# Spectral evaluation: where the products and the rounding of the angles are computed

## The chip, the cores and the metric

The kernel runs on one core of a Trainium2 chip. The metric is device time in microseconds (us) for one execution of the whole program, lower is better. The engines are named as the profile names them: PE is TensorE (matmuls; PEld is its weight load), DVE is VectorE, ACT is ScalarE, SP is the engine that issues the transfers.

## The reference, cut to what matters

Four layers in a row work on eight images of 32 channels with 256 by 256 points; each adds its output to its input. Two of them are convolutions and normalisations, one is a network of small bases over windows, one compares each point with its neighbours. The change lies in the second layer, a Laplace neural operator, and there in its last lines, which evaluate the sum over the poles on the grid:

```
wp1 = wp1r + 1j * wp1i
wp2 = wp2r + 1j * wp2i
...
e1 = jnp.exp(wp1[:, :, :, None] * zy[None, None, None, :])
e2 = jnp.exp(wp2[:, :, :, None] * zx[None, None, None, :])
tmp = jnp.einsum('abpq,bipz->abqiz', res1, e1)
x1 = jnp.real(jnp.einsum('abqiz,biqx->aizx', tmp, e2))
return x1 / (Sx * Sy)
```

The exponential of a complex number is a growth, exp(re · z), times the cosine and the sine of an angle, im · z. The angles reach beyond the interval from -pi to pi, so the kernel first subtracts the nearest whole number of turns.

## The kernel before, in words

The program is a chain of stages with a barrier between them. The stage that the change touches is `evaluate_residues`: it walks over the 32 output channels, and for each channel i it

- prepares the angles (`prepare`, on DVE): `ang` = z · w for the two grids (two instructions over 256 columns, L1342), the number of whole turns rounded by adding and subtracting the constant `ROUND` (L1345 and L1347), three steps that subtract the turns times a part of 2 pi (L1350), a clamp (L1352) and the absolute value (L1355);
- takes the growth, the sine and the cosine (`growth` and `waves_of`, on ACT: L1307, L1312, L1313), which need two function tables that take turns;
- multiplies growth by cosine and sine (`combine`, on DVE, L1363 to L1366) into `e1` and `e2`; `e1` then goes through memory (`put` and `copy`, issued by SP) into the layout `e1_all`;
- multiplies by the coefficients (`modes`, on PE, L1407: one half of the images per call, so two calls per channel); ACT copies each result from `t_ps` to `tmp` (`keep`, L1321, two copies per call);
- forms the eight output images (`image`, on PE, L1422 and L1423) in four banks of `o_ps`; DVE adds each to the input (`add`, L1375) and measures it (L1378), SP stores it.

Each engine runs its own list of these steps in a fixed order that `staged` writes out: a step with a number `ahead` works that many channels ahead of the images. On PE one channel is: images 0 and 1, `modes(1)`, images 2 to 5, `modes(0)` of the next channel, images 6 and 7. On DVE: the add of image 0, `prepare` two channels ahead, the adds of images 1 to 4, `combine`, the adds of images 5 to 7. On ACT: `keep(1)`, growth and waves two channels ahead, `keep(0)` of the next channel. PE may start image n only when DVE has done the add of image n-4, as there are four banks. The first two rounds of four channels are written out, the rest is a loop of four channels per pass.

A step waits on counters:

```
wait_past(pe, summed, n - 3)
...
act.wait_ge(t_ready, n + 1)
wait_past(act, o_ready, GROUP * (n - 1))
```

Of the kernel before, what the change touches and what calls it, by code (L numbers as in the profile page):

```python
# [25 lines left out]
ALU = mybir.AluOpType  # L26
ACT = mybir.ActivationFunctionType

P = 128
QUAD = 32  # L30
IMAGES, CH, ROWS, COLS = 8, 32, 256, 256
# [54 lines left out]
def wait_past(eng, sem, value):  # L86

    if not isinstance(value, int) or value > 0:
        eng.wait_ge(sem, value)
# [1118 lines left out]
def evaluate_residues(net, source, coef, target, stats):  # L1208
# [3 lines left out]
    DEEP = 4  # L1212
    SETS = IMAGES // GROUP
    BLOCK = KP // GROUP
    with ExitStack() as local:
        w = net.sb(local, "w", [P, 2, 2, CH])
        z = net.sb(local, "z", [P, 2, COLS])
        grow, ang, turns, sine, cosine = (net.sb(local, k, [P, 2, COLS]) for k in ("grow", "ang", "turns", "sin", "cos"))
        e1, e2 = net.sb(local, "e1", [P, 2, 2, COLS]), net.sb(local, "e2", [P, DEEP, 2, COLS])
        e1_all = net.sb(local, "e1_all", [P, 2, GROUP, COLS])  # L1220
        by_image = net.sb(local, "by_image", [P, 2, IMAGES // 2, GROUP, BLOCK])
# [4 lines left out]
        t_ps, o_ps = net.ps(local, "t_ps", [P, GROUP, BANK]), net.ps(local, "o_ps", [P, GROUP, BANK])  # L1226
        consts, angles, sines, grown, waves, t_ready, t_kept, o_ready, summed, turned = (net.sem(local, k) for k in (
            "consts", "angles", "sines", "grown", "waves", "t_ready", "t_kept", "o_ready", "summed", "turned"))
        signed = net.sem(local, "signed")
        loaded = [net.sem(local, f"loaded{j}") for j in range(2)]  # L1230
        stored = [net.sem(local, f"stored{j}") for j in range(2)]
        put_done = [net.sem(local, f"put_done{j}") for j in range(2)]
# [8 lines left out]

        def staged(*steps):

            stages = []
            for j in range(DEEP):
                for ahead, step in steps:
                    own = (j + ahead - 2) % DEEP
                    lag = (1 if j + ahead < 2 else 0)
                    stages.append((lag, lambda t, own=own, step=step: step(t, own)))
            return stages  # L1250

# [46 lines left out]
        @block.scalar  # L1298
        def _(act):
            s = nc.scalar  # L1300
            act.wait_ge(consts, 48)

            def growth(t, j):
                i = DEEP * t + j
                wait_past(act, waves, i)
                for n in range(2):
                    last = s.activation(grow[:, n, :], z[:, n, :], ACT.Exp, scale=w[:, n, 0, bass.ds(i, 1)])  # L1307
                last.then_inc(grown, 1)

            def waves_of(t, j):  # L1310
                act.wait_ge(angles, DEEP * t + j + 1)
                s.activation(sine[:], ang[:], ACT.Sin)  # L1312
                s.activation(cosine[:], turns[:], ACT.Sin, bias=half_pi[:, 0:1], scale=-1.0).then_inc(sines, 1)  # L1313

            def keep(group):
                def step(t, j):
                    n = SETS * (DEEP * t + j) + group
                    act.wait_ge(t_ready, n + 1)
                    wait_past(act, o_ready, GROUP * (n - 1))
                    for h in range(2):  # L1320
                        s.copy(tmp[:, group, 2 * h:2 * h + 2].rearrange("p a z n -> p (a z n)"),  # L1321
                               t_ps[:, 2 * h:2 * h + 2].rearrange("p a n -> p (a n)")).then_inc(t_kept, 1)
                return step
            pipeline(act, ROUNDS, staged((0, keep(1)), (2, growth), (2, waves_of), (1, keep(0))))

        @block.vector
        def _(dve):
            v = nc.vector
            v.memset(half_pi[:], 0.5 * np.pi)
            v.drain()  # L1330
            dve.wait_ge(turned, 16 * 2 * GROUP * GROUP)
            for r in range(2):
                sines_of = by_image[quad(2 * r + 1), 0]
                last = v.tensor_scalar(sines_of, sines_of, -1.0, None, ALU.mult)
            last.then_inc(signed, 1)
            dve.wait_ge(consts, 48)

            def prepare(t, j):
                i = DEEP * t + j
                wait_past(dve, sines, i)  # L1340
                for n in range(2):
                    v.tensor_scalar(ang[:, n, :], z[:, n, :], w[:, n, 1, bass.ds(i, 1)], None, ALU.mult)  # L1342
                v.drain()

                v.tensor_scalar(turns[:], ang[:], float(1 / (2 * np.pi)), ROUND, ALU.mult, ALU.add)  # L1345
                v.drain()
                v.tensor_scalar(turns[:], turns[:], ROUND, None, ALU.subtract)  # L1347
                for c in (TWO_PI_1, TWO_PI_2, TWO_PI_3):
                    v.drain()
                    v.scalar_tensor_tensor(ang[:], turns[:], -c, ang[:], ALU.mult, ALU.add)  # L1350
                v.drain()
                v.tensor_scalar(ang[:], ang[:], PI_BELOW, -PI_BELOW, ALU.min, ALU.max)  # L1352
                v.drain()

                v.scalar_tensor_tensor(turns[:], ang[:], -1.0, ang[:], ALU.mult, ALU.max).then_inc(angles, 1)  # L1355

            def combine(t, j):
                i = DEEP * t + j
                dve.wait_ge(sines, i + 1)
                dve.wait_ge(grown, i + 1)  # L1360
                wait_past(dve, copied[j % 2], COPIES * turn(t, j))
                wait_past(dve, o_ready, IMAGES * (i - 3))
                v.tensor_tensor(e1[:, j % 2, 0, :], grow[:, 0, :], cosine[:, 0, :], ALU.mult)  # L1363
                v.tensor_tensor(e1[:, j % 2, 1, :], grow[:, 0, :], sine[:, 0, :], ALU.mult)
                v.tensor_tensor(e2[:, j, 0, :], grow[:, 1, :], cosine[:, 1, :], ALU.mult)
                v.scalar_tensor_tensor(e2[:, j, 1, :], grow[:, 1, :], -1.0, sine[:, 1, :], ALU.mult, ALU.mult).then_inc(waves, 1)  # L1366

            def add(images):
                def step(t, j):
                    if images[0] == 0:  # L1370
                        dve.wait_ge(loaded[j % 2], 16 * IMAGES * (turn(t, j) + 1))
                        wait_past(dve, stored[j % 2], 16 * IMAGES * turn(t, j))
                    for a in images:
                        dve.wait_ge(o_ready, IMAGES * (DEEP * t + j) + a + 1)
                        v.scalar_tensor_tensor(xout[:, j % 2, a, :], o_ps[:, a % GROUP, :], 1.0 / (SUB * SUB), xin[:, j % 2, a, :],  # L1375
                                               ALU.mult, ALU.add).then_inc(summed, 1)
                        v.drain()
                        v.bn_stats(part[:, 6 * a:6 * a + 6], xout[:, j % 2, a, :])  # L1378
                    if images[-1] == IMAGES - 1:
                        v.drain()  # L1380
                        v.tensor_copy(stats[:, DEEP * t + j, :], part[:])
                        v.drain()
                return step
            pipeline(dve, ROUNDS, staged((0, add(range(0, 1))), (2, prepare), (0, add(range(1, 5))), (2, combine),
                                         (0, add(range(5, IMAGES)))))

# [1074 lines left out]
```

## Time and profile before

| | |
|---|---|
| median of 3 runs | 11226.11 us (11213.15 to 11228.06) |
| the profiled execution's own time | 11203.29 us |
| its span in the trace | 11201.4 us |
| `evaluate_residues` in the trace | from about 3738 to 4368 us |
| busy share over the span: PE, DVE, ACT | 80%, 82%, 75% |
| busy share from 3800 to 4330 us: PE, DVE, ACT | 99.6%, 90.0%, 46.9% |

The busy shares of the whole span are averages over stages with different limits. What the change can do is read from the stage that it touches, some 630 of the 11201 us.

### The profile page before, as it was taken

What the parts mean: (1) busy time and instruction counts of PE and PEld (TensorE: products, weight loads), DVE (VectorE), ACT (ScalarE), POOL (GpSimd) and SP (SyncE); (2) the same over time, 40 slices, a digit from 0 to 9 for tenths busy, and PEclk for the clock granted to TensorE, in tenths of its full rate; (3) what the DMA queues carried; (4) which work ended last, traced back from release to release, by engine and by line L of the source; (5) the groups of instructions that cost most, each with busy time, mean ns of one, the idle gap of its engine ahead of it and who ended that gap; (6) DMA issues with size and microseconds to landing.
All of it is one profiled execution on the core that took longest, in us unless ns stands there. A gap on an engine that the chain in (4) does not pass through costs nothing. (4 is left out here: it accounts for less than half of the span.)

```text
span 11201.4 us, 370739 instructions
## 1 busy us (share of the span) xinstructions
PE 8922.2 (80%) x158370; PEld 4410.3 (39%) x158370; DVE 9185.2 (82%) x10651; ACT 8405.5 (75%) x5579; POOL 0.2 (0%) x4
## 2 busy tenths in 40 slices
PE   0899879995666796788888888888888888888788
PEld 0333333333444675333333333333333333333354
DVE  6677756666776686899898989898999998989788
ACT  0555555555553443999999999999999999999798
POOL 0000000000000000000000000000000000000000
PEclk9999989997878998999999999999999999999899
DMA  7999789995663685555555555555555555555576
GB/s 284 250 256 256 220 235 264 264 247 228 270 243 107 192 274 181 100 106 106 102 105 103 105 104 104 104 104 104 104 104 104 104 106 103 105 103 97 150 212 201
DMA packets 1196360, 1823.06 MB, mean 163 GB/s; under 512 B 135200, under 2 KB 956448, under 8 KB 1124768
## 3 DMA queue, kind: packets, MB, share of 16 engines
q1 hardware_dynamic: 1195040, 1803.15, 64.0%
q8 instruction: 1110, 18.19, 0.7%
q14 instruction: 210, 1.72, 0.1%
HBM read 717.88 MB, written 411.04 MB: 101 GB/s over the span
## 5 line engine op out<-in xcount | busy, mean ns | idle before, releaser
L1968 DVE SCALAR_TENSOR_TENSOR grown_ex<-ratio,ex 128x2048 f32<-128x2048 f32 x1024 | 2330.5, 2286 | 281.2 <-issue 204.4
L2101 PE MATMUL out<-ex,kan_basis 32*32 32x512 f32 x32768 | 1426.6, 649 | 630.7 <-DVE z L1950 375.1
L1846 ACT ACTIVATE ex<-ex 128x2048 f32<-128x2048 f32 x1024 | 1925.4, 1898 | 4.1
L2101 PE MATMUL out<-grown_ex,kan_basis 32*32 32x512 f32 x32768 | 1593.8, 641 | 66.2 <-DVE grown_ex L1968 48.7
L556 PE MATMUL conv<-uc,w 128*32 128x512 f32 x12288 | 1445.8, 597 | 16.0 <-DMA uc<-u 15.8
L1842 ACT ACTIVATE ex<-kin,offset 128x2048 f32<-128x2048 f32 x512 | 1013.7, 1991 | 69.2 <-PE out L2101 62.4
L463 ACT ACTIVATE v<-conv,cb 128x512 f32<-128x512 f32 x512 | 351.7, 687 | 919.6 <-PE conv L556 538.2
L2101 PEld LDWEIGHTS out<-grown_ex,kan_basis 32*32 32x32 f32 x32768 | 540.5, 107 | 733.0 <-issue 644.0
L2101 PEld LDWEIGHTS out<-ex,kan_basis 32*32 32x32 f32 x32768 | 392.3, 106 | 1087.9 <-issue 1019.9
L556 PEld LDWEIGHTS conv<-uc,w 128*32 128x32 f32 x12288 | 461.8, 109 | 753.7 <-issue 646.8
L2240 DVE TENSOR_TENSOR d<-xt 128x2313 f32<-128x2313 f32 (+2 forms) x256 | 621.1, 2494 | 80.8 <-PE acc L2294 80.5
L2294 PE MATMUL acc<-d,weights 32*32 32x512 f32 x16384 | 626.8, 602 | 68.0 <-issue 62.7
L2262 ACT ACTIVATE d<-d,steep 128x2313 f32<-128x2313 f32 (+2 forms) x256 | 534.0, 2159 | 35.7 <-DVE d L2240 35.7
L1842 ACT ACTIVATE ex<-z,offset 128x2048 f32<-128x2048 f32 x256 | 504.1, 1993 | 31.1 <-DVE z L1934 28.1
L660 DVE TENSOR_TENSOR u<-xn,spread 128x512 f32<-128x512 f32 (+2 forms) x320 | 379.3, 1218 | 162.5 <-PE spread L521 162.3
L2063 PE MATMUL norm<-rstd,c_sel 32*128 32x128 f32 x10240 | 381.6, 285 | 163.9 <-DVE rstd L130 72.7
L1842 ACT ACTIVATE ex<-y,offset 128x2048 f32<-128x2048 f32 x256 | 509.4, 1990 | 0.0
L2053 PE MATMUL norm<-sq,c_kan_ones 128*32 128x128 f32 x10240 | 356.1, 279 | 182.7 <-DVE kin L1934 90.4
L2063 PEld LDWEIGHTS norm<-rstd,c_sel 32*128 32x128 f32 x10240 | 321.9, 188 | 443.3 <-DVE q L1920 229.7
L2097 PE MATMUL out<-ku,kan_silu 128*128 128x512 f32 x1024 | 473.6, 605 | 0.0
L2053 PEld LDWEIGHTS norm<-sq,c_kan_ones 128*32 128x32 f32 x10240 | 266.4, 111 | 482.9 <-DVE kin L1934 147.2
L2294 PEld LDWEIGHTS acc<-d,weights 32*32 32x32 f32 x16384 | 327.3, 103 | 313.6 <-issue 198.9
(282 smaller groups left out, 16045.8 us busy)
## 6 DMA issues: line engine op xcount, KB each, us to landing
uc<-u SPq DMA_DIRECT2D x2048, 129.0 KB, 3.3
xt<-in_x SPq DMA_DIRECT2D x128, 1024.0 KB, 7.0
t<-v SPq DMA_DIRECT2D x128, 1024.0 KB, 6.4
back_k<-ku SPq DMA_DIRECT2D x1024, 128.0 KB
xt<-in_x SPq DMA_DIRECT2D x32, 2048.0 KB, 7.5
xt<-t SPq DMA_DIRECT2D x64, 1024.0 KB, 6.6
tt<-t SPq DMA_DIRECT2D x64, 1024.0 KB, 10.6
x<-x SPq DMA_DIRECT2D x64, 1024.0 KB, 4.9
```

The costliest lines, as they stand in the source:

```text
L556: last = m.matmul(conv[QUAD * b:QUAD * b + QUAD, k % 2, :], w_sb[:, o, d, :], uc[:, h, b, 2 * p:2 * p + 2, d:d + COLS], start=(d == 0), st ...
L660: return v.tensor_tensor(inside(u[:, h, first_row:first_row + rows, 1:COLS + 1]), inside(xn[:, h, at].rearrange("p (r w) -> p r w", w=COLS ...
L1842: a.activation(ex[:, j], norm_out(kind, h), ACT.Square, bias=k["offset"][:, kind - 1, 2 * j:2 * j + 1]).then_inc(args, 1)
L1846: a.activation(ex[:, j], ex[:, j], ACT.Exp, scale=-1.0).then_inc(exps, 1)
L1968: v.scalar_tensor_tensor(grown_ex[:, j % 2], ratio[:], LARGEST, ex[:, j], ALU.min, ALU.mult).then_inc(grown, 1)
L2053: last = m.matmul(norm[rows(quarter), 0, 0:P], k["c_kan_ones"][:, 0 if kind in (K1, K2) else 1, i, :], sq[:, block_:block_ + P], start=(i ...
L2063: last = m.matmul(norm[:, quarter, P * i:P * i + P], k["c_sel4"][rows(quarter), i, :], y[rows(quarter), :], start=(i == 0), stop=(i == GRO ...
L2097: m.matmul(out[:, i, :], k["kan_silu"][:, kind - 1, :], silu_of(kind, h)[:, cols(i)], start=False, stop=False)
L2101: last = m.matmul(out[rows(i), g, :], k["kan_basis"][rows(g), kind - 1, n, :], base[rows(g), cols(i)], start=(n == 0), stop=(n == BASES - ...
L2240: v.tensor_tensor(d[:, h, n, rows, columns], there, xt[:, parity, h, rows, columns], ALU.subtract).then_inc(diff_ready, 1)
L2262: a.activation(t, t, ACT.Tanh, scale=steep[:, h:h + 1]).then_inc(tanh_ready, 1)
L2294: last = m.matmul(acc[quad(k), h, g, :], weights[quad(g), n, :], source_tile[quad(g), row + 2 * k:row + 2 * k + 2, column:column + COLS], ...
```

## The change

ACT gets a new step `multiply`, which works one channel further ahead than the other steps. It makes the two products (into a new tile `raw`) and the rounded number of turns (into a new tile `whole`, with the constants ROUND and -ROUND as a column each), as four instructions with the function Identity. DVE's `prepare` waits for them, and its first step in 2 pi reads `raw` and `whole`; the clamp and the absolute value stay. `staged` now takes the largest `ahead` of its steps in place of the fixed 2. At the start of the stage ACT also waits for `signed`, which DVE raises once the coefficients have come and their signs are turned, since the new constants are set ahead of that.

```
-        signed = net.sem(local, "signed")
+        signed, multiplied, whole_turns, rounder = (net.sem(local, k) for k in ("signed", "multiplied", "whole_turns", "rounder"))
...
             act.wait_ge(consts, 48)
+            act.wait_ge(signed, 1)
...
+            def multiply(t, j):
+                i = DEEP * t + j
+                wait_past(act, angles, i)
+                for n in range(2):
+                    last = s.activation(raw[:, n, :], z[:, n, :], ACT.Identity, scale=w[:, n, 1, bass.ds(i, 1)])
+                last.then_inc(multiplied, 1)
+                act.wait_ge(multiplied, i + 1)
+                s.activation(whole[:], raw[:], ACT.Identity, scale=float(1 / (2 * np.pi)), bias=rounding[:, 0:1]).then_inc(rounder, 1)
+                act.wait_ge(rounder, i + 1)
+                s.activation(whole[:], whole[:], ACT.Identity, bias=rounding[:, 1:2]).then_inc(whole_turns, 1)
...
-            pipeline(act, ROUNDS, staged((0, keep(1)), (2, growth), (2, waves_of), (1, keep(0))))
+            pipeline(act, ROUNDS, staged((0, keep(1)), (2, growth), (2, waves_of), (3, multiply), (1, keep(0))))
...
                 wait_past(dve, sines, i)
-                for n in range(2):
-                    v.tensor_scalar(ang[:, n, :], z[:, n, :], w[:, n, 1, bass.ds(i, 1)], None, ALU.mult)
-                v.drain()
-
-                v.tensor_scalar(turns[:], ang[:], float(1 / (2 * np.pi)), ROUND, ALU.mult, ALU.add)
-                v.drain()
-                v.tensor_scalar(turns[:], turns[:], ROUND, None, ALU.subtract)
-                for c in (TWO_PI_1, TWO_PI_2, TWO_PI_3):
+                dve.wait_ge(whole_turns, i + 1)
+                v.scalar_tensor_tensor(ang[:], whole[:], -TWO_PI_1, raw[:], ALU.mult, ALU.add)
+                for c in (TWO_PI_2, TWO_PI_3):
                     v.drain()
-                    v.scalar_tensor_tensor(ang[:], turns[:], -c, ang[:], ALU.mult, ALU.add)
+                    v.scalar_tensor_tensor(ang[:], whole[:], -c, ang[:], ALU.mult, ALU.add)
```

The line numbers of the changed kernel differ by up to 15 from those of before; the steps are the same. ACT's list for one channel in the steady part, from the table load of `growth` to the copies of `keep`, was this:

```order
L1307 ACT_TABLE_LOAD
L1307 ACTIVATE grow<-z,w 128x256 x2
L1312 ACT_TABLE_LOAD
L1312 ACTIVATE sin<-ang 128x512
L1313 ACTIVATE cos<-turns,half_pi 128x512
L1321 COPY tmp<-t_ps 128x1024 x4
```

In the changed kernel the same stretch of ACT's list reads:

```order
L1311 ACT_TABLE_LOAD
L1311 ACTIVATE grow<-z,w 128x256 x2
L1327 ACT_TABLE_LOAD
L1327 ACTIVATE sin<-ang 128x512
L1328 ACTIVATE cos<-turns,half_pi 128x512
L1318 ACTIVATE raw<-z,w 128x256 x2
L1321 ACTIVATE whole<-raw,rounding 128x512
L1323 ACTIVATE whole<-whole,rounding 128x512
L1336 COPY tmp<-t_ps 128x1024 x4
```

Four instructions stand between the cosine and the copies of `keep(0)`, and the number of table loads is the same, two per channel.

DVE's list for one channel of before, from the add of image 0 to the add of image 1, with `prepare` between them:

```order
L1375 SCALAR_TENSOR_TENSOR xout<-o_ps,xin 128x512
L1378 BN_STATS part<-xout 128x6
L1342 TENSOR_SCALAR ang<-z,w 128x256 x2
L1345 TENSOR_SCALAR turns<-ang 128x512
L1347 TENSOR_SCALAR turns<-turns 128x512
L1350 SCALAR_TENSOR_TENSOR ang<-turns,ang 128x512 x3
L1352 TENSOR_SCALAR ang<-ang 128x512
L1355 SCALAR_TENSOR_TENSOR turns<-ang 128x512
L1375 SCALAR_TENSOR_TENSOR xout<-o_ps,xin 128x512
```

The same piece of DVE's list in the changed kernel:

```order
L1387 SCALAR_TENSOR_TENSOR xout<-o_ps,xin 128x512
L1390 BN_STATS part<-xout 128x6
L1359 SCALAR_TENSOR_TENSOR ang<-whole,raw 128x512
L1362 SCALAR_TENSOR_TENSOR ang<-whole,ang 128x512 x2
L1364 TENSOR_SCALAR ang<-ang 128x512
L1367 SCALAR_TENSOR_TENSOR turns<-ang 128x512
L1387 SCALAR_TENSOR_TENSOR xout<-o_ps,xin 128x512
```

The four TENSOR_SCALAR instructions at the head of `prepare` are gone; nothing else on DVE is in another place.

At the head of the stage ACT began with the growth of channel 0:

```order
L1307 ACTIVATE grow<-z,w 128x256 x2
L1312 ACT_TABLE_LOAD
L1312 ACTIVATE sin<-ang 128x512
L1313 ACTIVATE cos<-turns,half_pi 128x512
L1307 ACT_TABLE_LOAD
```

In the changed kernel ACT begins there with `multiply` of channel 0, and that of channel 1 follows the first cosine:

```order
L1318 ACTIVATE raw<-z,w 128x256 x2
L1321 ACTIVATE whole<-raw,rounding 128x512
L1323 ACTIVATE whole<-whole,rounding 128x512
L1311 ACTIVATE grow<-z,w 128x256 x2
L1327 ACT_TABLE_LOAD
L1327 ACTIVATE sin<-ang 128x512
L1328 ACTIVATE cos<-turns,half_pi 128x512
L1318 ACTIVATE raw<-z,w 128x256 x2
```

The first growth and the first table load of the sine moved behind `multiply`, and so behind ACT's new wait for `signed`.

## Rows read from the trace of the kernel before

**Rows 1.** The page: span, and the busy time of each engine.

```profile
span 11201.4 us, 370739 instructions
PE 8922.2 (80%) x158370; PEld 4410.3 (39%) x158370; DVE 9185.2 (82%) x10651; ACT 8405.5 (75%) x5579; POOL 0.2 (0%) x4
```

**Rows 2.** Windows view: stretch, its length, busy us by engine, granted clock, DMA share, GB/s.

```profile
3800.00:4330.00 530.00, 527.65 (x5571) 424.89 (x5571) 476.92 (x869) 248.54 (x290) 0.00 (x0) 1.00 0.81 273
```

**Rows 3.** Waits from 3800 to 4330: who for whom, us, times, longest.

```profile
ACT tmp L1321 <- PE t_ps L1407: 279.4, 58, 7.2
PEld o_ps L1422 <- DVE xout L1375: 10.6, 23, 0.9
DVE xout L1375 <- PE o_ps L1423: 8.1, 17, 0.9
```

**Rows 4.** Timeline of PE in the stage: start us, us, instruction, [idle before <-releaser].

```profile
3786.65 1.96 PE L1407 MATMUL t_ps<-e_all,by_image 64*32 64x256 f32 x64
...
3930.65 1.96 PE L1407 MATMUL t_ps<-e_all,by_image 64*32 64x256 f32 x64
...
4048.26 0.71 PE L1422 MATMUL o_ps<-e,tmp 128*128 128x256 f32 x2 [0.45 <-DVE xout L1375]
...
4050.20 1.96 PE L1407 MATMUL t_ps<-e_all,by_image 64*32 64x256 f32 x64
...
4059.20 1.96 PE L1407 MATMUL t_ps<-e_all,by_image 64*32 64x256 f32 x64
...
4068.47 1.96 PE L1407 MATMUL t_ps<-e_all,by_image 64*32 64x256 f32 x64
...
4073.92 0.59 PE L1422 MATMUL o_ps<-e,tmp 128*128 128x256 f32 x2
...
4334.27 1.96 PE L1407 MATMUL t_ps<-e_all,by_image 64*32 64x256 f32 x64
...
4352.27 1.96 PE L1407 MATMUL t_ps<-e_all,by_image 64*32 64x256 f32 x64
```

**Rows 5.** Timeline of DVE: two adds of image 0 one loop pass apart, and `prepare`.

```profile
3967.57 0.69 DVE L1375 SCALAR_TENSOR_TENSOR xout<-o_ps,xin 128x512 f32<-128x512 f32 x1 [0.85 <-PE o_ps L1423]
...
4041.03 0.69 DVE L1375 SCALAR_TENSOR_TENSOR xout<-o_ps,xin 128x512 f32<-128x512 f32 x1 [0.81 <-PE o_ps L1423]
...
4042.42 0.60 DVE L1342 TENSOR_SCALAR ang<-z,w 128x256 f32<-128x256 f32 x2
4043.10 0.43 DVE L1345 TENSOR_SCALAR turns<-ang 128x512 f32<-128x512 f32 x1
...
4044.12 2.22 DVE L1350 SCALAR_TENSOR_TENSOR ang<-turns,ang 128x512 f32<-128x512 f32 x3
...
4047.53 0.68 DVE L1375 SCALAR_TENSOR_TENSOR xout<-o_ps,xin 128x512 f32<-128x512 f32 x1
```

**Rows 6.** Timeline of ACT in one channel.

```profile
4063.28 1.28 ACT L1307 ACT_TABLE_LOAD   x1
4064.58 0.91 ACT L1307 ACTIVATE grow<-z,w 128x256 f32<-128x256 f32 x2
...
4067.34 0.71 ACT L1313 ACTIVATE cos<-turns,half_pi 128x512 f32<-128x512 f32 x1
4070.61 1.93 ACT L1321 COPY tmp<-t_ps 128x1024 f32<-128x1024 f32 x2 [2.56 <-PE t_ps L1407]
```

**Rows 7.** The page's groups: Identity with a bias column, in another stage.

```profile
L463 ACT ACTIVATE v<-conv,cb 128x512 f32<-128x512 f32 x512 | 351.7, 687 | 919.6 <-PE conv L556 538.2
```

**Rows 8.** Timelines of DVE, ACT and PE at the start of the stage.

```profile
3760.99 0.85 DVE L1334 TENSOR_SCALAR by_image<-by_image 32x512 f32<-32x512 f32 x2 [23.16 <-DMA by_image<-coef]
...
3763.57 2.22 DVE L1350 SCALAR_TENSOR_TENSOR ang<-turns,ang 128x512 f32<-128x512 f32 x3
...
3766.38 0.69 DVE L1355 SCALAR_TENSOR_TENSOR turns<-ang 128x512 f32<-128x512 f32 x1
...
3767.10 0.63 ACT L1312 ACTIVATE sin<-ang 128x512 f32<-128x512 f32 x1 [23.12 <-DVE turns L1355]
...
3776.09 3.67 PE L1407 MATMUL t_ps<-e_all,by_image 64*32 64x256 f32 x64 [45.57 <-DMA e_all<-e_bounced]
```

More of the change, by code:

```diff
@@ L1218, in evaluate_residues @@
         grow, ang, turns, sine, cosine = (net.sb(local, k, [P, 2, COLS]) for k in ("grow", "ang", "turns", "sin", "cos"))
+        raw, whole = net.sb(local, "raw", [P, 2, COLS]), net.sb(local, "whole", [P, 2, COLS])
+        rounding = net.sb(local, "rounding", [P, 2])
         e1, e2 = net.sb(local, "e1", [P, 2, 2, COLS]), net.sb(local, "e2", [P, DEEP, 2, COLS])
@@ L1242, in staged @@
         def staged(*steps):
+            most = max(ahead for ahead, _ in steps)
             stages = []
@@ L1246, in staged @@
                 for ahead, step in steps:
-                    own = (j + ahead - 2) % DEEP
-                    lag = (1 if j + ahead < 2 else 0)
+                    own = (j + ahead - most) % DEEP
+                    lag = (1 if j + ahead < most else 0)
                     stages.append((lag, lambda t, own=own, step=step: step(t, own)))
@@ L1329, in _ @@
             v.memset(half_pi[:], 0.5 * np.pi)
+            v.memset(rounding[:, 0:1], ROUND)
+            v.memset(rounding[:, 1:2], -ROUND)
             v.drain()
```

## The prediction, made before the changed kernel was run

> **What bounds the kernel now.** I began at the page, only to see its limits. No engine is busy all of the time [rows 1], and these shares mix stages that have nothing to do with the change. All of the changed instructions lie in one stage, so the next view is the windows view of that stage's steady part, 3800 to 4330 us. There PE is busy for 527.65 of 530 us at a granted clock of 1.00, DVE for 476.92 and ACT for 248.54 [rows 2]. The reader is to see that PE has almost nothing left to give back, and that ACT is idle for half of the stretch. DVE's 90% hides the short gaps between dependent instructions, which are not counted as busy, so it says little by itself.
>
> The waits of the same stretch name what PE waits for: the add of an image on DVE, 23 times, 10.6 us on the weight-load side [rows 3]. Part of each of these is the ordinary gap that stands ahead of a matmul anyway, so I take the size of the loss from elsewhere, from PE's timeline. The two `modes` calls of a channel cut it into halves of equal work, each one `modes` and four images. The first half that I use starts at 3786.65 and the last `modes` starts at 4352.27, with 62 halves between them. From 3786.65 to 3930.65 lie sixteen halves of 144.00 / 16 = 9.00 us. From 4334.27 to 4352.27, where DVE has no `prepare` left to do, the two halves take 9.00 each as well. And inside the loop the half from 4050.20 to 4059.20 takes 9.00, while the next one, to 4068.47, takes 9.27 [rows 4]. So 9.00 is PE's own pace, met with all loads and stores running, and only the half in which PE must wait for DVE is longer. The total loss of PE over the stage is 565.62 - 62 x 9.00 = **7.62 us**.
>
> Where it comes from is seen on DVE. One pass of the loop, four channels, takes 4041.03 - 3967.57 = 73.46 us there, 18.37 per channel, against 18.00 for PE [rows 4, 5]. The idle 0.8 us at the head of a pass is put down to PE, but PE had left image 0 long before; it is DVE's own turn of the loop. So in the loop DVE sets the pace, by 0.37 us per channel. The place where PE feels it is image 5, which needs the add of image 1, and that add stands behind `prepare`: the add starts at 4047.53, and image 5 at 4048.26 after a wait [rows 4, 5].
>
> **The change, part by part.** (1) *DVE loses four instructions per channel.* From the start of the products, 4042.42, to that of the first step in 2 pi, 4044.12, pass 1.70 us, gaps included [rows 5]. That is what DVE gives up; the three steps, the clamp and the absolute value keep their shapes. One wait is new. I allow it 0 to 0.27 us, a third of the 0.8 us idle ahead of an add, where several waits and the turn of the loop lie together. DVE then needs 18.37 - 1.70 = 16.67 us per channel, 16.9 at the upper bound, 1.1 or more below PE's 18.00. The add of image 1 comes 1.70 us earlier and image 5 no longer waits. What is late next is nothing on DVE's side: it will wait for PE, some 1.3 us per channel. So of 1.70 x 32 = 54 us taken off DVE, only the 7.62 us that PE lost can come back. That is the ceiling of the gain in the steady part, and I take all of it; the floor is 0.
>
> (2) *ACT gains four instructions per channel.* The trace has no Identity on these tiles. The two products are like the two growths, 0.91 us for the pair. The two roundings have a bias column, like the cosine, 0.71, and an Identity of the same width takes 687 ns in another stage [rows 6, 7]. With three waits on its own results, each between 0.03 us (the absolute value ends at 3767.07, the sine starts at 3767.10 [rows 8]) and the same 0.27, `multiply` takes 0.91 + 2 x 0.71 + 0.1 to 0.8 = 2.4 to 3.1 us; I take **2.45**, nearer the cheap end, as the first row is a real hand-over of one result between two engines. It needs no table load of its own: the new list has two per channel, as before.
>
> Does it lie beside other work? Behind it on ACT's queue is `keep(0)`, and PE waits for that. In the channel shown the cosine ends at 4068.05 and the copies start at 4070.61, after 2.56 us of idle time [rows 6]. With PE at 9.00 per half the gap shrinks by 0.27 to 2.29. So `multiply` makes the first copy late by about 0.2 us, at the worst 0.8. Today that copy ends at about 4071.6, half of the pair of 1.93, and PE needs it for image 0 of the next channel at 4073.92, 2.3 us later [rows 4, 6]. The delay is covered; without this cover it would cost 0.2 x 31 = 6 us. `keep(1)` waits for PE by some 7 us (`keep` waits 279.4 us in 58 times, at the longest 7.2 [rows 3]) and is not touched. The wait of `multiply` for the angles of the channel before is met already, since the sine ahead of it waits for the same count. And DVE needs `whole` only at the next `prepare`, some 6 us after `multiply` has ended.
>
> [...] The trace has 0.43 us for a rounding on DVE and 0.71 for the like shape on ACT [rows 5, 6], so the moved work gets dearer, 2.45 in place of 1.70 us. [...] If the whole difference stood on the path, it would be 0.75 x 32 = 24 us to the bad; by the rows above it stands in an idle gap, so it isn't in my sum.
>
> (3) *The start of the stage.* This part is serial: signs, angles, sine and cosine, `combine`, the way of `e1` through memory, the first `modes` at 3776.09 [rows 8]. The signs end at 3761.84. Now ACT starts there with `multiply`, to 3764.29, and `prepare` follows with what it keeps, 3763.57 to 3767.07 = 3.50, to 3767.8. The growth (0.91) and the table load of the sine (1.28, taken like that of the growth), which were done earlier, now run beside `prepare`: 2.19 under 3.50, hidden. So the sine starts at 3767.8 in place of 3767.10, **0.7 us later**, and all that follows moves with it. The bounds are 0 and 3: 2.45 without any saving on DVE, rounded up for waits. The second channel's chain, where `multiply` follows the first cosine, ends about as before and has the time of the transfer as cover. SP's list is unchanged: its stores follow the adds, and the way of `e1` begins after `combine`, neither of which gets later against PE. The longer program and two tiles more I cost at nothing; they lie in code and memory that nothing waits for.
>
> The sum against the profiled execution's own time is 11203.29 - 7.62 + 0.7 = 11196.4, a gain of 6.9 us or 0.06%. The runs shown have their median 22.8 us above that execution, so I put the difference on the median: 11226.11 - 6.9 = **11219.2 us**. About 0.2%, some 22 us, is what a measurement of this kernel can tell from no change, so I forecast a real gain that can't be told from none by the time.
>
> **The rivals.** *VectorE's work was hidden anyway, or its new wait eats the saving.* Then the halves stay as they are and only the start counts: +0.7, 11226.8. For it: DVE's gaps in the loop are partly register work and not instructions. Against it: a quarter of the saving, 0.37 of 1.70 us, is enough to free PE.
>
> *ScalarE becomes the late one (the other side).* The place is `keep(0)` behind `multiply`. It decides from the point where `multiply` takes more than the gap and the cover together, 2.29 + 2.3 = 4.6 us; beyond that each microsecond costs 31 us over the stage. At 6 us, two and a half times my price, the time is 11226.1 - 6.9 + 43 = 11262. For it: a rounding costs ACT more than DVE, and no row shows what a wait of ACT on its own result costs. Against it: half of ACT is idle, and the rows give 3.1 at most. [...]
>
> *The 9.00 us of a half is itself a shared limit that the change relieves*, say if DVE's accesses to the banks slow down PE's. At DVE's new 16.7 per channel the stage would gain 32 x 1.3 = 42 us more: 11178. Against it stand the last halves, where DVE has no `prepare`, and which take 9.00 too.
>
> **How the numbers follow.** My forecast, a gain of 4 to 9 us, has 0.85; nothing gained or a few microseconds lost 0.07; ScalarE late by enough to see 0.04; the larger gain 0.04. Only the last two leave the band of 0.2%, so faster has 0.04, the same 0.92, slower 0.04. For the range I take the runs' own spread, 13 us below their median and 2 above, around my 11219: 11203 at the low end, which is the lowest run less the full gain and a little. At the high end 11232: the first rival's time and the upper bound of the start, 3 us more, and 3 us of the spread.
>
> **What would show it.** All halves from the second `modes` to the last at 9.00, 558.0 us in place of 565.6; no wait of PE for the adds; DVE's waits for PE in the steady part up from 8.1 to some 40 us; ACT's busy time there up by 29 x 2.35 = 68 to about 317 us; the idle time ahead of `keep(0)` gone; the first `modes` 0.7 us later after the signs. The prediction is wrong if a wait of PE for `tmp` appears at image 0, if halves of other than 9.00 remain, or if a stage outside of this one has moved by more than these few microseconds.

## The result, and the profile after

The changed kernel takes **11187.71 us** (median of 9 runs, 11176.99 to 11197.17) against 11222.74 us for the kernel before in the same series: a ratio of **0.9971, 95% interval [0.9961, 0.9981]**, a gain of 35 us or 0.29%. That is more than the 0.2% that a measurement can tell, and it lies 15 us below the low end of the predicted range. The profiled execution took 11176.99 us, its span is 11175.2 us, 26.2 us shorter than before [rows 1].

The page after, with the line of the instruction queue and the group that will matter (columns as in [rows 1, 7]; q14 is a queue for instructions; moving VectorE's code by eight places takes its packets from 210 to 71, as the experiments below show):

```profile
span 11175.2 us, 370660 instructions
PE 8893.0 (80%) x158370; PEld 4403.9 (39%) x158370; DVE 9143.3 (82%) x10525; ACT 8477.4 (76%) x5707; POOL 0.2 (0%) x4
...
q14 instruction: 210, 1.72, 0.1%
...
L1980 DVE SCALAR_TENSOR_TENSOR grown_ex<-ratio,ex 128x2048 f32<-128x2048 f32 x1024 | 2330.7, 2286 | 240.8 <-issue 105.2
```

**The stage that was changed did what was forecast.** The windows view of the same 530 us as [rows 2]:

```profile
3800.00:4330.00 530.00, 530.00 (x5640) 433.21 (x5640) 448.15 (x766) 313.29 (x405) 0.00 (x0) 1.00 0.82 279
```

PE is busy all of the time, at the same granted clock of 1.00, the higher of the two levels in the trace's clock records, 1.00 and 0.50. The waits of that stretch, which answer to [rows 3]:

```profile
ACT tmp L1336 <- PE t_ps L1419: 207.3, 30, 7.2
DVE xout L1387 <- PE o_ps L1435: 36.5, 64, 1.3
```

PE's wait for the adds is gone from the list, and now VectorE waits for PE, 36.5 us in place of 8.1. PE's timeline, the second `modes`, one in the loop and the last one, as in [rows 4]:

```profile
3789.13 1.96 PE L1419 MATMUL t_ps<-e_all,by_image 64*32 64x256 f32 x64
...
4059.13 1.96 PE L1419 MATMUL t_ps<-e_all,by_image 64*32 64x256 f32 x64
4068.13 1.96 PE L1419 MATMUL t_ps<-e_all,by_image 64*32 64x256 f32 x64
...
4347.13 1.96 PE L1419 MATMUL t_ps<-e_all,by_image 64*32 64x256 f32 x64
```

From the second `modes` to the last there are 558.00 us, 62 halves of 9.00; the pair that took 9.27 before takes 9.00. ACT in one channel, as in [rows 6]:

```profile
3797.19 0.71 ACT L1328 ACTIVATE cos<-turns,half_pi 128x512 f32<-128x512 f32 x1
3797.80 0.89 ACT L1318 ACTIVATE raw<-z,w 128x256 f32<-128x256 f32 x2
3798.73 0.72 ACT L1321 ACTIVATE whole<-raw,rounding 128x512 f32<-128x512 f32 x1
3799.48 0.72 ACT L1323 ACTIVATE whole<-whole,rounding 128x512 f32<-128x512 f32 x1
3800.20 1.93 ACT L1336 COPY tmp<-t_ps 128x1024 f32<-128x1024 f32 x2
```

`multiply` takes 3800.20 - 3797.80 = 2.40 us and the copies of `keep(0)` follow at once: the idle time ahead of them is used up.

**Where the other 20 us came from.** VectorE sets a constant at the head of the stage and another behind it; the time between them is a measure of the stage. The timeline of before, these two rows and the first and last instruction of the third layer, the network over windows:

```profile
3737.77 0.06 DVE L1329 MEMSET half_pi<- 128x1 f32 x1 [0.90 <-PEq L168]
...
4369.02 0.17 DVE L1468 MEMSET ones<- 128x128 f32 x1 [2.46 <-PEq L168]
...
4401.35 0.17 DVE L1551 TENSOR_SCALAR one_more<-scale_of_image 128x8 f32<-128x8 f32 x1 [15.23 <-DMA scale_of_image<-scale]
...
10472.19 0.69 DVE L2224 COPY xt<-mean 128x10 f32<-128x10 f32 x8
```

The same four of after:

```profile
3741.20 0.06 DVE L1344 MEMSET half_pi<- 128x1 f32 x1 [0.90 <-PEq L168]
...
4363.90 0.17 DVE L1480 MEMSET ones<- 128x128 f32 x1 [2.47 <-PEq L168]
...
4396.52 0.17 DVE L1563 TENSOR_SCALAR one_more<-scale_of_image 128x8 f32<-128x8 f32 x1 [15.51 <-DMA scale_of_image<-scale]
...
10438.06 0.69 DVE L2236 COPY xt<-mean 128x10 f32<-128x10 f32 x8
```

The evaluation went from 631.25 to 622.70 us, -8.5. The window stage, in which no line was changed, went from 6070.8 to 6041.5 us, **-29.3**. Ahead of the evaluation 3.4 us were lost; the last stage, which compares each point with its neighbours, took 729.2 and 737.2 us. In the traces of all the runs below it takes 729 to 740 us with the code of before (four, mean 734.2) and 734 to 752 with the new code (nine, mean 740.0); more of that in what stays open.

In the window stage VectorE runs a loop of 29 passes of about 186 us each, with 28 turns between them. At a turn stand a copy to `stats` and then the first product `grown_ex` of the next pass. VectorE's timeline at one such turn, before:

```profile
5563.94 0.18 DVE L1959 COPY stats<-part 128x24 f32 x1 [0.26 <-issue]
5571.41 2.29 DVE L1968 SCALAR_TENSOR_TENSOR grown_ex<-ratio,ex 128x2048 f32<-128x2048 f32 x1 [7.30 <-issue]
```

And after:

```profile
5551.54 0.18 DVE L1971 COPY stats<-part 128x24 f32 x1 [0.26 <-issue]
5556.32 2.29 DVE L1980 SCALAR_TENSOR_TENSOR grown_ex<-ratio,ex 128x2048 f32<-128x2048 f32 x1 [4.60 <-PE out L2113]
```

VectorE stands still at each turn: 5.85 us in the mean before (4.88 to 7.36), 4.80 after (4.54 to 5.02). 28 x 1.05 = 29.4 us, the whole of what the window stage gained. The releaser named on the second row, a result of PE, is only the one that came last. The page of before has the same group as the last row of after above; the 204.4 us in which it waited for nothing that the profile shows became 105.2:

```profile
L1968 DVE SCALAR_TENSOR_TENSOR grown_ex<-ratio,ex 128x2048 f32<-128x2048 f32 x1024 | 2330.5, 2286 | 281.2 <-issue 204.4
```

VectorE's program is shared by all stages. The change took 82 instructions out of the part ahead of this loop (the multiplications of the steps that are written out, with the drains between them), so the loop of 352 instructions, unchanged itself, now begins at place 3386 of that program in place of 3468. That the place of the code is the cause was the theory; the rivals were ScalarE's program, which grew by 59 instructions, the new split of work, and chance.

### The profile page after: what moved, and what is told of

It is laid out like the page before. It is cut to its first block and busy times, and to the rows that moved or that the text cites. A ratio compares the mean times of both kernels' runs of the same rounds, so it can differ in the third digit from the quotient of the medians.

```text
span 11175.2 us, 370660 instructions
## 1 busy us (share of the span) xinstructions
PE 8893.0 (80%) x158370; PEld 4403.9 (39%) x158370; DVE 9143.3 (82%) x10525; ACT 8477.4 (76%) x5707; POOL 0.2 (0%) x4
## 3 DMA queue, kind: packets, MB, share of 16 engines
q14 instruction: 210, 1.72, 0.1%
## 5 line engine op out<-in xcount | busy, mean ns | idle before, releaser
L1980 DVE SCALAR_TENSOR_TENSOR grown_ex<-ratio,ex 128x2048 f32<-128x2048 f32 x1024 | 2330.7, 2286 | 240.8 <-issue 105.2
```

What stands on the lines that cost most here:

```text
L1980: v.scalar_tensor_tensor(grown_ex[:, j % 2], ratio[:], LARGEST, ex[:, j], ALU.min, ALU.mult).then_inc(grown, 1)
```

## The experiments

An empty instruction below is a `drain` at the head of the window stage, ahead of the loop. It computes nothing; it moves the loop, and the code behind it, to a later place in the program. In the trace of the first run below the 82 of them take 3.73 us, from 4381.84 to 4385.57, and VectorE has its next work only at 4396.30. All runs are compared with the kernel before on the same chip.

**Undo the move alone.** The changed kernel with 82 empty instructions of VectorE; the loop begins at 3468 again:

```
+            for _ in range(82):
+                v.drain()
```

> The changed kernel with 82 drains on VectorE in an idle stretch ahead of the window stage, so that VectorE's code from there on lies where it lay before; ScalarE's stays as in the changed kernel. Theory A (the unforeseen part comes from where VectorE's loop of the window stage lies in its instruction stream, through the fetch at the loop's branch): the idle time at the branch returns from 4.8 to about 5.9 us with three 8 KB fetches per pass, the window stage from 6042 to about 6071 us, the time to some 29 us above the changed kernel, ratio to before about 0.999. Rival B (ScalarE's code place, or the stage's other timing): nothing moves, ratio stays near 0.997.

Measured: 11206.04 us, ratio 1.0003 [0.9994, 1.0012]. The window stage is back at 6065.7 us, the mean pause at 5.75 us. The evaluation stays at 623.6 us. The new split of work and ScalarE's longer program are still in this kernel, so neither of them made the window stage shorter, and the gain that can be measured goes with the place of VectorE's code. The fetches that the expectation speaks of are the packets of q14, 8192 bytes each. From one turn to the next there are five of them, here and in the kernel before; three stand near the turn, in this run 0.67, 2.73 and 8.55 us after the loop's branch in the mean, and VectorE's first instruction behind the branch at 4.97. The 8 us of the evaluation don't show in the total; the last stage took 743.3 us in that execution.

**Make the move alone.** The kernel before, without the change, with 46 empty instructions; 3468 + 46 = 3514 is 128 places behind 3386. What 128 places mean to the fetches is shown with the trace of this run, below.

```
+            for _ in range(46):
+                v.drain()
```

> The kernel before with 46 drains on VectorE in the same idle stretch: 46 forward is the same place as 82 back in blocks of 128 instructions (8 KB at 64 B). Nothing else changes. Theory A: idle time at the branch 4.8 us, window stage about 6042 us, a gain of some 29 us, ratio about 0.9974, with the evaluation stage untouched. Rival B: no change, ratio 1.000.

Measured: 11186.71 us, ratio 0.9984 [0.9975, 0.9993]; window stage 6033.0 us, mean pause 4.78 us, evaluation 629.7 us. The old code gains 18 us by this alone, where the change gained 35 (and 26 when it was run again, below). The expected 0.9974 lies just outside the interval.

That 46 forward is the same place as 82 back is seen in the records of the packets and of VectorE's instructions, in which drains, register instructions and branches stand too, so that each has its place in the program. In the changed kernel, with the loop at 3386, the last three of the five packets of a pass start when VectorE has come to the places 3435, 3566 and 3694, here to 3563, 3694 and 3822 (each within one place in all 28 passes): 128 later, all three. So with a packet of 8192 bytes to 128 instructions there are 64 B to one.

**The rival on ScalarE's program.** The kernel before with 57 empty instructions of ScalarE:

```
+        @block.scalar
+        def _(act):
+            for _ in range(57):
+                nc.scalar.drain()
```

> The kernel before with 57 drains on ScalarE (and its branch) in the same idle stretch, so that ScalarE's code of the window stage lies where it lies in the changed kernel; VectorE's stays. Theory A: no change, ratio 1.000, idle time at VectorE's branch 5.9 us. Rival B in its form with ScalarE's place: about 0.9974.

Measured: 11204.75 us, ratio 1.0003 [0.9993, 1.0012]; mean pause 5.78 us. ScalarE's program is not the cause.

**Half of the change.** Only the products move to ScalarE, the rounding stays on VectorE; 34 empty instructions keep the loop at 3468:

```
-                act.wait_ge(multiplied, i + 1)
-                s.activation(whole[:], raw[:], ACT.Identity, scale=float(1 / (2 * np.pi)), bias=rounding[:, 0:1]).then_inc(rounder, 1)
...
+                v.tensor_scalar(whole[:], raw[:], float(1 / (2 * np.pi)), ROUND, ALU.mult, ALU.add)
+                v.drain()
+                v.tensor_scalar(whole[:], whole[:], ROUND, None, ALU.subtract)
```

> Only the two products are moved to ScalarE, the rounding stays on VectorE; 34 drains keep VectorE's window loop at its place of before. VectorE gives up some 0.7 us per channel in place of 1.70. By the halves of the evaluation stage a quarter of the saving is enough: all halves 9.00 us, 558.0 from the second to the last, evaluation stage 7 to 9 us shorter, window stage as before, ratio about 0.9993. If the whole saving were needed, halves of over 9.00 remain.

Measured: 11203.34 us, ratio 1.0000 [0.9991, 1.0009]. The halves take 558.00 us, all of them 9.00, and the evaluation 622.2: the products alone free PE, as a saving of some 0.4 us per channel was to be enough. With the pause at 5.96 us the total is that of before.

**The changed kernel again,** as a base for the runs that follow.

> The changed kernel once more, beside the next three on one chip. Theory A: idle time at VectorE's branch 4.8 us, two 8 KB fetches there, window stage about 6042 us, evaluation stage about 623 us, ratio 0.996 to 0.998.

Measured: 11176.59 us, ratio 0.9978 [0.9969, 0.9987]; mean pause 4.78 us. Two packets start near the turn, 2.29 and 7.71 us after the branch in the mean.

**Find the edge.** The changed kernel with 74 and with 92 empty instructions, so that the loop begins at 3460 and at 3478, 8 ahead of the place of before and 10 behind it.

What the two expectations call the sharper theory can be read against the same records of the kernel before. In all of its 28 passes packets start at 3572 or 3573 and at 3689 or 3690. The next starts 0.42 to 0.86 us after the branch, which is at 3819 (0.64 in the mean), and a second one 2.83 us after it in the mean. With the loop at 3386, where the branch is at 3737, no packet starts between 3694 and the branch, and only one stands in the pause, 2.31 us after the branch. So some 128 places apart a packet starts as VectorE comes to a place, the last time just ahead of the end of the loop at 3468, and the packet that the branch waits for starts 0.52 us later there. What a packet holds the trace doesn't tell: that the second is the one of the branch's target is read from the order alone.

> The changed kernel with 74 drains, so that VectorE's window loop ends 8 instructions earlier than in the kernel before. Theory A in its sharper form (the loop's end lies just behind the edge of a block of 128 instructions, entering the block starts a fetch of the one after it, and the fetch of the branch's target stands behind that one): the edge isn't entered, idle time 4.8 us, two fetches, window stage about 6040 us, ratio about that of the changed kernel. If instead nearness to the edge is enough, or the whole neighbourhood is bad: 5.8 us as with 82.

> The changed kernel with 92 drains: VectorE's window loop ends 10 instructions later than in the kernel before. Theory A, sharper form: the block is entered some instructions and microseconds ahead of the branch, so its fetch of the next block is done or further along by then: idle time between 4.8 and 5.8 us, nearer 4.8, still three fetches near the branch. Rival: 5.8 us or more.

Measured with 92: 11151.76 us, ratio 0.9956 [0.9941, 0.9972], window stage 6020.4 us, and a mean pause of 4.88 us, as expected. The three packets near the turn are there as well: the first starts 4.06 us before the copy has ended, at place 3820, the other two 2.33 and 7.88 us after the branch. Measured with 74: **11061.02 us, ratio 0.9878 [0.9863, 0.9894]**, window stage 5930.8 us, and no turn with a pause of over 0.78 us. This was not expected: the pause did not grow smaller, it went away. The page of that run:

```profile
q14 instruction: 71, 0.58, 0.0%
...
L1982 DVE SCALAR_TENSOR_TENSOR grown_ex<-ratio,ex 128x2048 f32<-128x2048 f32 x1024 | 2331.2, 2287 | 174.2 <-issue 74.4
```

Of 210 packets on q14 there are 71 left. In the window stage the kernel before has 160, this run 20. From turn to turn the kernel before has five packets in each of 28 passes, this run none in any. In the runs that stall, one packet starts near the tenth instruction of the loop, and those further on start at these places:

| loop at | branch at | places at which the further packets start |
|---|---|---|
| 3386 | 3737 | 3434 to 3435, 3566, 3694 |
| 3468 | 3819 | 3572 to 3573, 3689 to 3690, 3819 |
| 3478 | 3829 | 3563 to 3573, 3688, 3820 |
| 3514 | 3865 | 3562 to 3563, 3694, 3822 |

The loops begin at four places, and still the packets start near the same few, at or up to 13 places behind 3432, 3560, 3688 and 3816. Those lie 128 apart. That gives a new theory, for the next runs to decide: these are the edges of blocks, a loop of 352 that touches three blocks is not fetched again (the run at 3460 has no packet in 28 passes), and one that touches a fourth is fetched anew in each pass (140 packets in 28) and waits for that at the turn. The rival was that the place at 3460 is a special one.

**Test it at three more places.** The changed kernel with 64 empty instructions (3450); the kernel before, without the change, with 110 (3578); the changed kernel with 38 (3424).

> The changed kernel with 64 empty instructions of VectorE ahead of its window loop, which then begins at 3450 of its program, ten places earlier than in the run with 74, whose window stage lost its stall. If what counts is how many blocks of 128 instructions the loop of 352 touches (three stay held, four are fetched anew in every pass), this place also touches three: VectorE's idle time at the branch under 1 us a pass, some 20 fetches in the stage instead of 161, a window stage of about 5931 us, and in all about 11060 us, ratio about 0.988. If the place with 74 was special through its edge alone, the stall of about 4.8 us a pass is back and the time is that of the changed kernel, about 11180 us, ratio about 0.997.

> The kernel before, without the change, with 110 empty instructions of VectorE ahead of its window loop, which then begins at 3578, at the same distance from a block's edge as in the run of the changed kernel with 64. If the place alone does it: idle time at the branch under 1 us a pass, some 20 fetches, a window stage of about 5931 us, evaluation 630 us as in the kernel before, and in all about 11068 us, some 7 us above the changed kernel with 64 by the evaluation stage. If the stall goes only where the products and the rounding have moved to ScalarE, it stays at about 4.8 us a pass, about 11187 us, ratio about 0.998.

> The changed kernel with 38 empty instructions of VectorE ahead of its window loop, which then begins at 3424. If blocks count, the loop here touches a fourth one: the stall is back at about 4.8 us a pass, with about 161 fetches in the stage, a window stage of about 6040 us, and in all about 11180 us, ratio about 0.997. If it is merely the number of empty instructions ahead, or a place earlier in the program than some bound, that frees the loop, this run is about 11060 us like the ones with 64 and 74.

Measured with 64: **11058.93 us, ratio 0.9873 [0.9857, 0.9890]**, 20 packets, window stage 5921.2 us. The same turn as above, in its timeline:

```profile
5537.66 0.18 DVE L1973 COPY stats<-part 128x24 f32 x1 [0.26 <-issue]
5538.60 2.29 DVE L1982 SCALAR_TENSOR_TENSOR grown_ex<-ratio,ex 128x2048 f32<-128x2048 f32 x1 [0.76 <-issue]
```

Measured for the kernel before with 110: 11070.82 us, ratio 0.9880 [0.9864, 0.9897], 20 packets, window stage 5923.7 us, evaluation 631.4 us. So a shift of code without the change gains four times what the change gained.

Measured with 38: 11230.51 us, ratio 1.0022 [1.0013, 1.0032]. The pause is back, 4.78 us in the mean, with 160 packets; that much was expected. But the window stage took 6091.8 us, 50 us more than that of the changed kernel, and the total was missed by as much. Its waits from 4800 to 10200 us (who for whom, us, times, longest) hold one that no other kernel has:

```profile
DVE t L120 <- issue: 56.3, 29, 2.7
```

The timeline of VectorE at one turn shows the place:

```profile
5188.51 0.18 DVE L1973 COPY stats<-part 128x24 f32 x1 [0.26 <-issue]
5193.39 2.29 DVE L1982 SCALAR_TENSOR_TENSOR grown_ex<-ratio,ex 128x2048 f32<-128x2048 f32 x1 [4.70 <-PE out L2115]
5195.78 0.23 DVE L116 TENSOR_SCALAR rstd<-q 128x128 int32<-128x128 int32 x1
5196.08 0.29 DVE L118 TENSOR_TENSOR t<-rstd 128x128 f32<-128x128 f32 x1
5197.61 0.29 DVE L120 TENSOR_TENSOR t<-t,q 128x128 f32<-128x128 f32 x1 [1.24 <-issue]
```

Between L118 and L120 stands one drain, at place 3432. The same instructions wait there in no other run, so I take this for a block's edge: the turn brings a block of which only the last eight or nine instructions are the loop's (the drain itself begins on time), and the next block is late too. A packet starts 6.5 to 8.5 us after the branch, and the instruction behind the drain begins 1.56 to 1.63 us after it has landed, at all 28 turns; in the other runs it begins 0.04 to 0.05 us after the product ahead of the drain has ended. With this edge the size can be worked out. The free loop at 3460 ends with 3811, the one at 3468 that stalls ends with 3819, so another block begins between 3812 and 3819, 380 to 387 places behind 3432; three blocks of 127 to 129 instructions. The further packets in a pass of this run start at 3559 and at 3701 or 3702. All places agree with edges at about 3432, 3560, 3688, 3816 and 3944:

| loop at | kernels | blocks | packets | pause, mean us | window stage, us |
|---|---|---|---|---|---|
| 3468 to 3819 | before, and the runs with 82, 57 and 34 | 4, the last by some 4 | 160 | 5.75 to 5.96 | 6063 to 6071 |
| 3478 to 3829 | with 92 | 4 | 161 | 4.88 | 6020.4 |
| 3386 to 3737 | after, twice | 4 | 161 | 4.78, 4.80 | 6041.5, 6040.4 |
| 3514 to 3865 | before with 46 | 4 | 161 | 4.78 | 6033.0 |
| 3424 to 3775 | with 38 | 4, the first by 8 or 9 | 160 | 4.78 and 1.9 | 6091.8 |
| 3460 to 3811 | with 74 | 3 | 20 | below 0.8 | 5930.8 |
| 3450 to 3801 | with 64 | 3 | 20 | below 0.8 | 5921.2 |
| 3578 to 3929 | before with 110 | 3 | 20 | below 0.8 | 5923.7 |

The trace has the fetches themselves too. In the pause of before that is shown above, from 5564.12 to 5571.41 us, q14 moves two packets, one from 5565 to 5566 and one from 5568 to 5569; in that of after, from 5551.72 to 5556.32, it moves one, from 5554 to 5555 (the view of the queues for these three microseconds, columns as on the page):

```profile
q14 instruction: 1, 0.01, 7.1%
...
q14 instruction: 1, 0.01, 3.6%
...
q14 instruction: 1, 0.01, 2.7%
```

By the trace's records of the packets it is so at all 28 turns: two in the pause with the loop at 3468, one in the other runs that stall, none in the three runs within three blocks, where VectorE still takes 0.73 to 0.76 us from the copy to the product. In every run that stalls the product starts 1.8 to 2.1 us after the last of these packets has landed, so the pause ends with a fetch. They also tell why it is 1 us longer at 3468. There the packet that ends the pause starts 3.28 us after the copy in the mean and takes 0.55 us, against 2.45 and 0.35 in after, because another goes ahead of it at 1.09 us. That answers to what the expectation for the run with 74 had named, a fetch that starts when the last block is entered; in the run with 92, which enters that block ten instructions earlier, such a packet starts 4.0 to 4.3 us before the copy's end, and the pause is short again.

The page gives 1.72 MB for 210 packets, 8.2 KB each. In all ten runs that stall, VectorE takes its first instruction behind the branch 4.3 to 5.2 us after it in the mean, with one or two packets between; in the three that don't, 0.28 to 0.30 us after it, with none. A loop of 352 instructions was not fetched again over three blocks.

**The other side of the prediction.** The changed kernel with six more Identity instructions in `multiply`, into tiles that nothing reads, so that `multiply` takes 6 us:

```
+                for k in range(6):
+                    s.activation(spare[:, k], raw[:], ACT.Identity, scale=float(1 / (2 * np.pi)), bias=rounding[:, 0:1])
```

> The changed kernel with six more Identity instructions (into tiles that nothing reads) inside multiply, some 0.65 us each, so that multiply takes about 6.4 us and passes the 4.6 us at which the prediction put the point where PE begins to wait for the copies of keep(0). By the prediction's sum: (6.4 - 4.6) x 31 = about 56 us lost in the evaluation stage, with PE waiting for tmp at image 0. If the cover is larger than worked out: halves stay at 9.00.

Measured: 11224.45 us, ratio 1.0024 [1.0013, 1.0034]; the window stage is that of after, 6041.2 us. ACT's timeline gives `multiply` 4061.09 - 4055.10 = 5.99 us:

```profile
4055.10 0.89 ACT L1319 ACTIVATE raw<-z,w 128x256 f32<-128x256 f32 x2
4056.03 3.79 ACT L1323 ACTIVATE spare<-raw,rounding 128x512 f32<-128x512 f32 x6
4059.72 0.71 ACT L1324 ACTIVATE whole<-raw,rounding 128x512 f32<-128x512 f32 x1
4060.46 0.72 ACT L1326 ACTIVATE whole<-whole,rounding 128x512 f32<-128x512 f32 x1
4061.09 1.91 ACT L1339 COPY tmp<-t_ps 128x1024 f32<-128x1024 f32 x2
```

The waits from 3800 to 4330 have PE's wait for `tmp` at the first images, which neither kernel has:

```profile
PE o_ps L1437 <- ACT tmp L1339: 32.8, 27, 1.3
```

The 62 halves took 601.19 us, 43.2 more than in the changed kernel. The prediction had priced its rival at 43 us for a `multiply` of 6 us.

## Why the prediction was wrong, step by step

**The step that failed** is the last sentence of the part on the start: "The longer program and two tiles more I cost at nothing; they lie in code and memory that nothing waits for." No row stood behind it, and both halves were wrong. VectorE's program got shorter, by 82 instructions (ScalarE's grew by 59), and VectorE did wait for its code, in a pause of 5.85 us at each of 28 turns in another stage. The move took 29.3 us off the window stage in the profiled execution; the runs that make the move alone, or undo it, show that it is the cause. The row that would have told lay on the page of before: `grown_ex` with 281.2 us of idle time ahead of it, 204.4 of them waiting for nothing that the profile shows. I looked at no stage but the changed one. The sum's other terms amount to some 7 us, so the code's place decided both the gain that can be measured and the miss of the range. The prediction's own last sentence names the sign that came: a stage outside of the changed one moved. That the time fell, as forecast, is luck: another place would have given a loss, as the run with 38 shows.

**VectorE's saving: right, and so was what it is worth in this stage.** All of 7.62 us came back, no more: 565.62 against 558.00. The ordinary gap that the prediction left out of PE's waits is there in both traces: the weight load stands idle for at most 0.3 us ahead of `modes` and 0.4 us behind it without waiting for anything that the profile shows (18.8 us in 58 times and 23.5 in 57 before, 19.2 in 59 and 24.3 in 59 after). The new wait of `prepare` costs nothing that shows, and VectorE waits 36.5 us for PE where some 40 were forecast. The products alone were enough, as the rival on hidden work had it worked out (0.37 of 1.70 us).

**ScalarE's cost: right.** 2.40 us against 2.45, ACT's busy time 313.29 us against about 317; the copies of `keep(0)` are reached without idle time and PE does not notice. The decision point of 4.6 us and the price of 31 us for each microsecond beyond were tested together, in one run, and gave 43.2 us for 43. The "some 6 us" until DVE needs `whole` were misread: on before's trace they are 8.5, from 4068.05 + 2.45 to the next products at 4078.96; nothing hung on it.

**The start: mis-sized, without weight.** From the end of the signs to the first `modes` passed 14.25 us before and 15.39 after, +1.1 in place of +0.7. ACT begins 0.11 us after the signs, DVE 0.11 after the rounding, and 0.23 us more arose on the way through memory. At the second `modes` it had been made good, 24.81 before against 23.88 after; but the kernel before with empty instructions had 22.6 there in two of its three runs, so that difference can't be put down to the change.

**The rivals.** The larger gain was named for another reason, a limit shared by VectorE and PE; the halves stayed at 9.00, so that one fell. What the first rival says of VectorE's gaps is in the trace of before: of the 0.81 us ahead of the add at 4041.03, register instructions and the branch take 0.31. ScalarE's lateness did not occur with the change's own four instructions. The place of code was no rival at all.

**What stays open.** The evaluation is shorter in every trace with the new code (622.2 to 623.6 us, 625.1 in the run with 38, 676.3 with the six more, against 629.7 to 631.4), by some 7 us, but that is too little for the totals: the changed kernel with 64 and the kernel before with 110, both with the loop within three blocks, are 11.9 us apart by their medians and 6.7 by their means, with four runs each whose values overlap. The last stage, longer by 5.8 us in the mean with the new code, may take back most of it, which would fit the ratios of 1.0003 and 1.0000 with the loop back at 3468; its scatter is as large, and no run was made for it. Why the window stage at 3478 takes 20 us less than after at the same pause was not tried. How many blocks VectorE can hold is not shown either: the runs show only that a loop touching three is not fetched again, and that one touching four is.

## What to carry to other kernels

The edit took 82 instructions out and so moved every later loop of the same engine's program. One of them touched a fourth block, and paused for 4.8 to 6.0 us in place of 0.8, 28 times. So read the idle time at the turn of each long loop and the packets of the instruction queues before predicting any edit as local, and judge an edit's own worth with the later code put back in its place. The best version found is the changed kernel with 64 empty instructions, 11058.93 us, of which nearly all comes from the place of a loop in another stage.

## What the runs showed of the hardware

- The packets that bring VectorE's instructions have 8192 bytes and start, within the loop, at places 128 apart: 3435, 3566 and 3694 with the loop at 3386, 3563, 3694 and 3822 with it at 3514. The loop of 352 that touches three such blocks is not fetched again over 28 turns; touching four, it is, with five packets in each pass (160 or 161 in place of 20 in the stage) and a mean pause of 4.8 to 6.0 us at the turn in place of 0.8.
- The pause ends with a fetch: the first product starts 1.8 to 2.1 us after the last packet of the pause has landed.
- Eight places in the program are worth 132 to 140 us: with the loop at 3460 the window stage takes 5930.8 us, at 3468 between 6063 and 6071.
- With only eight or nine of the loop's instructions in the first block, the next block is late as well, 1.9 us in each pass (56.3 us in 29 waits).
- In the changed kernel a result that ACT hands to its own next instruction through a counter costs about 0.03 us (3798.73 + 0.72 to 3799.48).
